# Reordering the steps of a two-layer spectral MLP pipeline on eight cores

## The chip, the cores and the metric

The kernel runs on the 8 cores of one Trainium2 chip (two dies, cores 0 to 3 and 4 to 7). The cores don't talk to each other: each has one batch entry, and each writes 8 of the 64 output images. The metric is the device time of the slowest core in microseconds (us). Engines are called PE (matrix), DVE (vector), ACT (scalar), POOL (GpSimd) and SP (the DMA queue).

## The reference, cut to what matters

Four layers in a row work on x of shape (2, 32, 128, 128). The first two are attention blocks in the Fourier domain, and both end in the same MLP, which is where the kernel is edited:

```python
attention = _inorm(projd + xa, norm_g[1], norm_b[1])
an = _inorm(attention, norm_g[2], norm_b[2])
m = _fno_layer(an, wM0, wM0s, bM0s, (H, W), (norm_g[3], norm_b[3]), act=True)
m = _fno_layer(m, wM1, wM1s, bM1s, (H, W), (norm_g[4], norm_b[4]), act=False)
output = _inorm(m, norm_g[5], norm_b[5]) + attention
```

`_inorm` takes mean and variance over one 128x128 image. `_fno_layer` is: a 2D real FFT, a product with weights on 64x33 modes, the inverse FFT, `_inorm` of that, plus a scaled copy of the input (the skip), and with `act=True` a GELU. Group norms stand between the layers. Layers three and four (a filtered up- and downsampling, and one more spectral convolution) aren't touched.

## The kernel before, in words

A core holds all 32 images of its batch entry, in 8 units of 4 images (`NU = 8`, 512 columns). In each of the two attention layers (`L`), the end of the attention and the MLP form one software pipeline, `for i in range(STEPS)` with 28 steps. Every engine runs through this loop by itself and in program order; semaphores tie them together. The MLP has 16 passes (`NM = 16`): m = 0 to 7 is the first spectral layer on units 0 to 7, m = 8 to 15 the second one. In step i, as far as the indices exist:

- PE, in this order: `ga` of m = i-3 (L1098, 4 matmuls, forward transform in y; it needs unit m of XA, or for m over 7 the GELU of unit m-8); `zi` (L1106) and `p` (L1115), the last inverse transforms of the attention; `gb` of m = i-4 (L1127, transform in x); the mean matmuls of an image-norm round (`pe_mean`, L333); `h` of m = i-9 (L1147, last inverse transform); the variance matmuls (`pe_var`, L339); `zc` of m = i-5 (L1162, first inverse transform); `first_moments` (L1079, L1081, L1083).
- ACT: copies of `zc` (L825), of `ga` (L833) and of `zi` (L839), then the GELU of unit i-10 (L843), then `h` scaled and shifted by the norm's factors into HH (L853, m = i-9), and at the end of the pipeline the last scaling (L864, 8 instructions for two units).
- DVE: `first_var` (L1474, L1476); the skip terms of unit i-10 (L1506, 4 instructions, between which `first_scale`, `minus_mean` and `first_offset` are put), or for the second spectral layer one 512-column skip (L1559) and the image statistics (L411, 4 instructions); `p` plus the residual into XA (L1567) with its statistics (L411); `first_stats` (L1438: 4 statistics over the rows of ZM, m = i-6); the two `product`s with the weights (L1463, L1465, m = i-4); between and after these the small operations `sum_of_halves`, `centred`, `squared` (L1444, L1447, L1451); the mean-to-variance part `dve_var_in` (L350 to L353), `plus_attention` (L1521, unit i-17) and `dve_var_out` (L362).
- POOL: the power -0.5 of the variances (`power`, L706), the sum and the negation of the products (L596, L721), and the last additions into XR (L730, 512 columns each).

The norm inside the first and second spectral layer ("first" rounds g = 0 to 7, one for two passes m, in steps 7, 9, ... 21) gets its statistics before the last inverse transform: the mean and the energy of ZM's rows are summed by PE over 66 partitions. A round starts in step i with `first_stats` of an odd m = i-6, and PE's `first_moments` closes the step; `first_var` on DVE and the power on POOL follow in step i+1, the factors in step i+2, where ACT uses them. "attention" and "again" rounds are in steps 5 and 9, "second" rounds in 20, 22, 24 and 26. `PE` runs 12 instructions for the 6 matmuls of `first_moments`:

```python
for odd in range(2):
    mm(bank[4][:, MEAN:MEAN + 8], column(C_MEAN), ...)
for odd in range(2):
    mm(bank[4][:, VAR:VAR + 8], column(C_POWER), ...)
for odd in range(2):
    last = mm(bank[4][:, VAR:VAR + 8], column(C_SPREAD), ...)
```

After the loop of a layer, `group_norm` on DVE waits for all of XR (L389 are its first statistics).

Of the kernel before, what the change touches and what calls it, by code (L numbers as in the profile page):

```python
# [40 lines left out]
C_POWER, C_SPREAD, C_MEAN, C_HALF = (C_EDGE + 258 + i for i in range(4))  # L41
NCONST = C_EDGE + 262
# [19 lines left out]
def shape_constants():  # L62
# [39 lines left out]
    t[:, C_POWER], t[:, C_SPREAD] = weight / 2, weight / 128  # L102
# [34 lines left out]
def build(nc, io):  # L137
# [6 lines left out]
    with ctx:  # L144
# [90 lines left out]
        HH = GG  # L235
# [146 lines left out]
        def group_norm(dve, k):  # L382

            if k == 3:
                dve.wait_ge(S["x2_done"], NU)
            elif k >= 1:
                dve.wait_ge(S["x_done"], 4 * k)
# [206 lines left out]
        def _(gp):  # L594
# [29 lines left out]
            for L in range(NL):  # L624
# [83 lines left out]
                for i in range(STEPS):  # L708
                    for kind, k in powers(i):
                        if kind == "first":  # L710
                            power(L, kind, k)
# [10 lines left out]
                    for kind, k in powers(i):  # L722
                        if kind != "first":
# [10 lines left out]
            gp.wait_ge(S["x_done"], 8)  # L734
# [20 lines left out]
        def _(act):  # L755
            act.wait_ge(S["eps_set"], 1)
            for L in range(NL):
# [60 lines left out]
                for i in range(STEPS):  # L818
                    if 0 <= i - AHEAD - 3 < NM:
# [7 lines left out]
                        last.then_inc(S["zc_ready"], 1)  # L827
                    if 0 <= i - AHEAD < NM:
# [5 lines left out]
                    if i < NU:  # L834
                        k = L * NU + i
                        act.wait_ge(S["zi_psum"], k + 1)
                        if i >= 2:
                            act.wait_ge(S["p_psum"], k - 1)
                        nc.scalar.activation(sb[0:66, ZC + 512 * (i % 2):ZC + 512 * (i % 2) + 512], bank[4][0:66, :], ACT.Copy).then_inc(S["zi_ready"], 1)  # L839
                    if 0 <= i - AHEAD - 7 < NU:  # L840
                        u = i - AHEAD - 7
                        act.wait_ge(S["pre_gelu"], L * NU + u + 1)
                        nc.scalar.activation(sb[:, FF + 512 * u:FF + 512 * u + 512], sb[:, HH + 512 * u:HH + 512 * u + 512], ACT.Gelu).then_inc(S["gelu_ready"], 1)  # L843
                    if 0 <= i - AHEAD - 6 < NM:
# [10 lines left out]
                        last.then_inc(S["h_ready"], 1)  # L855
                    if second_round(i - 1) is not None:
# [61 lines left out]
        def _(pe):  # L918
# [3 lines left out]
            for L in range(NL):  # L922
# [145 lines left out]
                def first_moments(g):  # L1068
# [7 lines left out]
                    st = ST + 192 + 48 * (g % 2)  # L1076
                    column = lambda c: at(CST + c, [[0, 128]], 0, 66)
                    for odd in range(2):
                        mm(bank[4][:, MEAN:MEAN + 8], column(C_MEAN), at(st + 1 + 3 * odd, [[6, 8]], 0, 66), start=odd == 0, stop=odd == 1)  # L1079
                    for odd in range(2):  # L1080
                        mm(bank[4][:, VAR:VAR + 8], column(C_POWER), at(VS + 80 + odd, [[2, 8]], 0, 66), start=odd == 0, stop=False)  # L1081
                    for odd in range(2):
                        last = mm(bank[4][:, VAR:VAR + 8], column(C_SPREAD), at(st + 2 + 3 * odd, [[6, 8]], 0, 66), start=False, stop=odd == 1)  # L1083
                    last.then_inc(S["first_psum"], 1)

                for i in range(STEPS):
                    if 0 <= i - AHEAD < NM:
                        m = i - AHEAD
                        k = L * NM + m
                        if m < NU:  # L1090
                            pe.wait_ge(S["p_used"], NU * L + m + 1)
                        else:
                            pe.wait_ge(S["gelu_ready"], NU * L + m - NU + 1)
                        if m >= 1:
# [651 lines left out]
```

## Time and profile before

| | |
|---|---|
| median of three runs | 1083.75 us (1080.32 to 1084.41) |
| profiled execution, its own time | 1084.75 us |
| its span on core 0, the slowest | 1083.0 us |
| spans of the eight cores | 1067.3 to 1083.0 us |
| PE, DVE, ACT, POOL busy | 74, 55, 24, 36% of the span |
| pipeline of layer 1 on core 0 | 218.5 to 362.1 us |
| pipeline of layer 2 on core 0 | 562.9 to 705.4 us |

The profile is of one execution and one core. A "chain" is the path of work that ended last, followed back from the end. "Idle before" an instruction is time its engine waited, with the instruction that released it. The granted clock is given as a share of full speed: 1.00 is 2.4 GHz and 0.50 is 1.2 GHz.

### The profile page before, as it was taken

Reading aid. Unit: us, or ns where it says so; the run is one execution under the profiler, and the core shown is the slowest. Engines: PE = TensorE matmul, PEld = TensorE weight load, DVE = VectorE, ACT = ScalarE, POOL = GpSimd, SP = SyncE. Lnnn points to the kernel's source line nnn. Section 1 sums busy time; section 2 is a strip of 40 time slices with the busy share of each in tenths; the row PEclk is TensorE's granted clock in tenths of the full one; section 3 lists DMA queues with packets and bytes.
Section 4 is the critical chain, followed back from the end, with each engine's and each line's share of the span. In section 5 each row is a group of like instructions: output and inputs, shape, how many; then the busy total and the mean of one; then the engine's idle time right before and its main releaser. Section 6 shows DMA issues by size and latency. Waiting matters only on the chain.

```text
span 1083.0 us, 20875 instructions; the slowest of 8 cores (1067.3 to 1083.0 us)
## 1 busy us (share of the span) xinstructions
PE 803.3 (74%) x8508; PEld 582.5 (54%) x8508; DVE 590.8 (55%) x1585; ACT 263.1 (24%) x639; POOL 391.9 (36%) x514
## 2 busy tenths in 40 slices
PE   0257799989995128889999998408499999379656
PEld 0254566688885116575668887303144434259554
DVE  3857678835677585848965568681011211614332
ACT  0012112222655203101223375501011111063000
POOL 5853258814444892407852444520000000310000
PEclk9986899988885558789999697558799999689888
DMA  7047101120000006621100000049721200045871
GB/s 209 1 98 104 52 24 49 32 68 2 2 2 0 0 1 123 80 52 38 47 19 2 2 2 1 0 105 224 167 62 49 69 28 2 0 79 114 165 134 28
DMA packets 84524, 60.48 MB, mean 56 GB/s; under 512 B 49032, under 2 KB 69676, under 8 KB 84300
## 3 DMA queue, kind: packets, MB, share of 16 engines
q1 hardware_dynamic: 84429, 59.14, 25.2%
q8 instruction: 68, 1.11, 0.5%
q14 instruction: 27, 0.22, 0.1%
HBM read 47.30 MB, written 8.86 MB: 52 GB/s over the span
## 4 chain that ended last, share of the span: by engine, by line
PE 58%; DVE 26%; issue 4%; SPq 3%; ACT 3%; DMA 3%; POOL 2%; DVEq 0%; ACTq 0%
PE bank L1177 5%; PE bank L1061 5%; PE bank L1195 4%; PE bank L1028 4%; PE bank L1272 3%; PE bank L1098 3%; PE bank L1254 3%; DVE columns L416 3%; DVE low_columns L411 3%; PE bank L1006 3%; PE bank L1040 2%; DVE low_columns L389 2%; PE bank L986 2%; SPq L564 2%; DVE columns L1363 2%
## 5 line engine op out<-in xcount | busy, mean ns | idle before, releaser
L694 POOL TENSOR_TENSOR columns<-columns 128x128 f32<-128x128 f32 (+1 forms) x272 | 121.2, 448 | 75.9 <-DVE columns L1413 74.0
L1413 DVE TENSOR_TENSOR columns<-bank,columns 128x384 f32<-128x384 f32 (+1 forms) x272 | 126.4, 536 | 17.4 <-PE bank L1028 17.2
L1177 PE MATMUL bank<-x_rows,up_mats 120*128 120x512 f32 x160 | 79.3, 640 | 34.6 <-DMA x_rows<-scratch_x 34.6
L1615 DVE SCALAR_TENSOR_TENSOR columns<-bank,columns 128x512 f32<-128x512 f32 x40 | 26.1, 688 | 144.5 <-ACT columns L878 144.5
L596 POOL TENSOR_TENSOR columns<-columns 128x132 f32<-128x132 f32 (+4 forms) x76 | 60.2, 793 | 112.6 <-DVE columns L1465 101.0
L333 PE MATMUL bank<-low_columns 128*128 128x8 f32 (+2 forms) x72 | 16.9, 356 | 101.5 <-DVE low_columns L389 53.5
L750 POOL MEMSET columns<- 128x12544 f32 x1 | 10.6, 10552 | 208.7 <-DVE low_columns L1620 208.7
L706 POOL TENSOR_TENSOR low_columns<-low_columns 128x8 f32<-128x8 f32 (+1 forms) x32 | 65.8, 2056 | 22.4 <-DVE low_columns L362 14.4
L1177 PEld LDWEIGHTS bank<-x_rows,up_mats 120*128 120x128 f32 x160 | 30.4, 201 | 77.6 <-issue 61.8
L333 PEld LDWEIGHTS bank<-low_columns 128*128 128x128 f32 x72 | 15.3, 295 | 103.2 <-DVE low_columns L411 49.0
L1028 PE MATMUL bank<-columns,low_columns 96*128 96x384 bf16 (+1 forms) x272 | 64.4, 334 | 6.3 <-DVE columns L1413 2.0
L1061 PE MATMUL bank<-columns 128*32 128x128 f32 (+1 forms) x1632 | 58.7, 278 | 0.7 <-POOL columns L694 0.7
L853 ACT ACTIVATE columns<-bank,low_columns 128x128 f32<-128x128 f32 x128 | 48.1, 456 | 39.4 <-PE bank L1147 39.2
L1363 DVE TENSOR_TENSOR columns<-columns,bank 128x1024 f32<-128x1024 f32 x44 | 50.4, 1212 | 10.6 <-PE bank L986 10.6
L878 ACT ACTIVATE columns<-bank 128x512 f32<-128x512 f32 x40 | 22.1, 599 | 116.0 <-PE bank L1182 116.0
L1195 PE MATMUL bank<-columns 128*32 128x512 f32 x448 | 49.9, 594 | 0.0
L1061 PEld LDWEIGHTS bank<-columns 128*32 128x32 f32 x1632 | 40.4, 111 | 13.8 <-ACT columns L814 9.2
L1147 PE MATMUL bank<-low_columns,columns 66*128 66x128 f32 x256 | 46.9, 340 | 0.0
L1028 PEld LDWEIGHTS bank<-columns,low_columns 96*128 96x128 bf16 x272 | 21.8, 99 | 41.5 <-DVE columns L1413 35.6
L1098 PE MATMUL bank<-low_columns,columns 128*128 128x128 f32 x256 | 43.3, 322 | 0.0
L986 PE MATMUL bank<-columns 128*32 128x256 f32 x432 | 33.1, 457 | 12.6 <-DVE columns L1363 12.3
L1147 PEld LDWEIGHTS bank<-low_columns,columns 66*128 66x128 f32 x256 | 40.3, 239 | 2.1 <-issue 0.7
(203 smaller groups left out, 1646.0 us busy)
## 6 DMA issues: line engine op xcount, KB each, us to landing
x_rows<-scratch_x SPq DMA_DIRECT2D x24, 418.8 KB
columns<-in_w3r SPq DMA_DIRECT2D x12, 520.0 KB, 11.0
columns<-in_w3i SPq DMA_DIRECT2D x12, 520.0 KB, 12.8
columns<-scratch_xb SPq DMA_DIRECT2D x32, 192.0 KB
scratch_xn<-columns SPq DMA_DIRECT2D x2, 2048.0 KB, 9.6
columns<-scratch_xn SPq DMA_DIRECT2D x8, 512.0 KB, 10.3
low_columns<-in_w3r SPq DMA_DIRECT2D x4, 520.0 KB, 10.7
low_columns<-in_w3i SPq DMA_DIRECT2D x4, 520.0 KB, 12.0
```

The source lines that it names most:

```text
L596: link(nc.gpsimd.tensor_tensor(o, a, b_, op), gp, "pool")
L694: nc.gpsimd.tensor_tensor(form(1), form(0), form(1), add).then_inc(S["comb_ready"], 1)
L706: nc.gpsimd.tensor_tensor(r, r, at(ROOT, [[0, n]]), ALU.pow).then_inc(S["rstd_ready"], 1)
L986: last = mm(bank[4][32 * r:32 * r + 32, 0:256], at(X2 + NI * (tf + j), [[1, 32]]), sb[:, o:o + 256], start=j + f == 0, stop=j == KJ - 1 an ...
L1028: mm(bank[REP[r]][:, 0:3 * KY * nk], sb[0:96, SEL:SEL + 512].bitcast(bf16)[:, 128 * c:128 * c + 128], moving, start=True, stop=True).then_ ...
L1061: last = mm(bank[3 + 3 * (kk % 2)][32 * r:32 * r + 32, n * part:n * part + n], sb[:, at_ + 32 * c:at_ + 32 * c + 32], at(BX + 384 * (k % N ...
L1098: last = mm(bank[0][:, 128 * j:128 * j + 128], sb[:, o:o + 128], cst(C_FA, 128), start=True, stop=True)
L1147: last = mm(bank[(3, 5)[m % 2]][:, 128 * j:128 * j + 128], sb[0:66, o:o + 128], cst(C_D, 128, 0, 66), start=True, stop=True)
L1177: mm(bank[k % 4][:, :], up_mats[0:3 * RX, 128 * shifts:128 * shifts + 128], at_part(x_rows, BLK * (k % (2 * NB)) + 3 * shifts, [[NP_, 4], ...
L1195: last = mm(bank[4][32 * block_:32 * block_ + RY, :], back(1 if block_ == 0 else 0, dq), at(o, [[NP_, 4], [1, W]]), start=dq == 0, stop=dq ...
L1363: last = v.tensor_tensor(at(ZZ + 3072 * (k % 2) + 1024 * f, [[32, 32], [1, 32]]), at(X2 + NI * (j + KJ * f), [[0, 32], [1, 32]]), pat(j // ...
L1413: v.tensor_tensor(sb[:, o:o + n], bank[(0, 1, 2, 7)[c % 4]][:, 0:n], sb[:, x:x + n], mult).then_inc(S["bx_ready"], 1)
```

## The change

Five things are edited, all in the pipeline's loop.

1. DVE: in each step `first_stats` stands ahead of the skip terms, and waits for the copy of `zc` first. `first_scale`, `minus_mean`, `first_offset` are put between its four instructions; `sum_of_halves`, `centred`, `squared` and a new `spread` between the four skip terms. `product` moves behind the addition and `dve_var_in`. `dve_var_out` (and with it the power on POOL) of an attention or second round moves from the end of step i to the start of step i+1, `second_factors` to the end of step i+1.
2. `first_moments`: `spread` adds the rows' own variances on DVE, and the mean is taken from the sums that `sum_of_halves` has made, so 3 matmuls are left of 6.
3. PE: `ga` moves behind `gb`, the mean matmuls ahead of `gb`, the variance matmuls behind `zc`.
4. ACT: `zi` copy ahead of the `ga` copy, GELU behind the scaling of `h`. POOL: all powers but "again" stand ahead of the products' sum.
5. The last of the eight additions into XR is done by DVE, not by POOL.

```diff
@@ first_moments (PE)
-                    st = ST + 192 + 48 * (g % 2)
                     column = lambda c: at(CST + c, [[0, 128]], 0, 66)
+                    mm(bank[4][:, MEAN:MEAN + 8], column(C_MEAN), at(QQ + 32, [[1, 8]], 0, 66), start=True, stop=True)
                     for odd in range(2):
-                        mm(bank[4][:, MEAN:MEAN + 8], column(C_MEAN), at(st + 1 + 3 * odd, [[6, 8]], 0, 66), start=odd == 0, stop=odd == 1)
-                    for odd in range(2):
-                        mm(bank[4][:, VAR:VAR + 8], column(C_POWER), at(VS + 80 + odd, [[2, 8]], 0, 66), start=odd == 0, stop=False)
-                    for odd in range(2):
-                        last = mm(bank[4][:, VAR:VAR + 8], column(C_SPREAD), at(st + 2 + 3 * odd, [[6, 8]], 0, 66), start=False, stop=odd == 1)
+                        last = mm(bank[4][:, VAR:VAR + 8], column(C_POWER), at(VS + 80 + odd, [[2, 8]], 0, 66), start=odd == 0, stop=odd == 1)
@@ powers (POOL: the order)
-            kinds = (("first", first_round(i - 1)), ("again", attention_round(i - 1)), ("attention", attention_round(i)), ("second", second_round(i)))
+            kinds = (("first", first_round(i - 1)), ("attention", attention_round(i - 1)), ("second", second_round(i - 1)), ("again", attention_round(i - 1)))
@@ last additions (POOL)
-                        for k in (2 * second_round(i - 1), 2 * second_round(i - 1) + 1):
+                        q = second_round(i - 1)
+                        for k in (2 * q, 2 * q + 1)[:2 if q < NU // 2 - 1 else 1]:
@@ DVE, new function
+                def spread(st):
+                    v.scalar_tensor_tensor(at(VS + 80, two, 0, 66), at(st + 2, [[6, 8], [3, 2]], 0, 66), 1 / 64, at(VS + 80, two, 0, 66), mult, add).then_inc(S["first_in"], 1)
@@ DVE, the head of a step
+                    if moved_hf is not None:
+                        dve.wait_ge(S["var_ready"], rounds["rstd"] + 1)
+                        v.tensor_copy(col(AV + 16 * moved_hf, 16), bank[7][:, VAR + 16 * moved_hf:VAR + 16 * moved_hf + 16])
+                        dve_var_out(dve, 16, 16 * moved_hf)
+                    if measured is not None:
+                        dve_var_out(dve, 8, 48 + 8 * (measured % 2))
+                    n = i - AHEAD - 3
+                    stats = 0 <= n < NM
+                    if stats:
+                        dve.wait_ge(S["zc_ready"], L * NM + n + 1)
+                    if ready is not None:
+                        scale = first_scale(ready)
+                    if stats:
+                        first_stats(n, 0)
+                        first_stats(n, 1)
...
+                    m, st = i - AHEAD - 7, ST + 192 + 48 * (n // 2 % 2)
+                    skips, odd = 0 <= m < NU, stats and n % 2 == 1
                     if skips:
                         dve.wait_ge(S["h_ready"], L * NM + m + 1)
+                        skip_term(m, 0)
+                    if odd:
+                        after(taken)
+                        halves = sum_of_halves(st)
+                    if skips:
+                        skip_term(m, 1)
...
@@ DVE, the end of a step
+                    if 0 <= i - AHEAD - 1 < NM:
+                        product(i - AHEAD - 1)
+                    if moved_hf is not None:
+                        dve.wait_ge(S["rstd_ready"], power_of(L, "attention", moved_hf))
+                        attention_again(16 * moved_hf)
+                    if further is not None:
+                        dve.wait_ge(S["rstd_ready"], power_of(L, "again", further))
+                        next_factors(16 * further)
+                    if measured is not None:
+                        second_factors(measured)
                     if 0 <= i - AHEAD - 14 < NU:
                         plus_attention(i - AHEAD - 14)
@@ DVE, behind the loop
+                k = NU - 1
+                dve.wait_ge(S["out_ready"], NU * (L + 1))
+                v.tensor_tensor(col(XR + 512 * k, 512), col(XR + 512 * k, 512), col(HH + 512 * k, 512), add).then_inc(S["x_done"], 1)
```

The moved blocks of PE and ACT are the same lines in another place.

## Rows read from the trace of the kernel before

**Rows 1.** The page's first line.

```profile
span 1083.0 us, 20875 instructions; the slowest of 8 cores (1067.3 to 1083.0 us)
```

**Rows 2.** PE in windows: stretch, length, busy (instructions), granted clock, DMA share, GB/s.

```profile
253.00:258.00 5.00, 5.00 (x25) 0.50 0.00 0
...
283.00:288.00 5.00, 5.00 (x44) 0.59 0.01 3
```

**Rows 3.** PE's timeline, layer 1: start, us, instruction, and idle before it.

```profile
238.67 0.62 PE L339 MATMUL bank<-low_columns 128*128 128x16 f32 x4 [1.74 <-DVE low_columns L353]
...
252.78 0.85 PE L1079 MATMUL bank<-low_columns 66*128 66x8 f32 x4 [1.86 <-DVE low_columns L1451]
```

**Rows 4.** The chain in layer 1, fill and steady steps: start, us, what.

```profile
226.97 0.89 PE bank L1098 x8
...
228.73 0.89 PE bank L1115 x8
...
250.91 0.77 DVE low_columns L1438 x4
...
279.08 0.99 PE bank L1098 x8
...
291.15 0.99 PE bank L1098 x8
292.14 0.62 PE bank L1127 x16
292.76 1.09 PE bank L1147 x8
293.85 1.03 PE bank L1162 x16
...
298.74 0.61 PE bank L1079 x4
...
300.25 0.99 PE bank L1098 x8
```

**Rows 5.** The chain in layer 2: steps 3 and 12.

```profile
571.26 0.89 PE bank L1098 x8
...
626.01 0.99 PE bank L1098 x8
```

**Rows 6.** ACT's timeline, layer 1.

```profile
270.91 1.28 ACT L843 ACT_TABLE_LOAD   x1
...
301.77 0.62 ACT L843 ACTIVATE columns<-columns 128x512 f32<-128x512 f32 x1
302.99 1.50 ACT L853 ACTIVATE columns<-bank,low_columns 128x128 f32<-128x128 f32 x4 [0.60 <-PE bank L1147]
304.37 0.65 ACT L825 ACTIVATE columns<-bank 66x256 f32<-66x256 f32 x2
```

**Rows 7.** DVE's timeline, layer 1: the four skip terms.

```profile
279.27 1.13 DVE L1506 SCALAR_TENSOR_TENSOR columns<-columns,low_columns 128x128 f32<-128x128 f32 x4
```

**Rows 8.** POOL's timeline, layer 1: a power of 16 columns.

```profile
267.18 2.92 POOL L706 TENSOR_TENSOR low_columns<-low_columns 128x16 f32<-128x16 f32 x1 [1.26 <-DVE low_columns L362]
```

**Rows 9.** The chain in layer 1, the drain of the pipeline.

```profile
309.01 0.46 PE bank L1083 x4
...
347.66 1.66 POOL low_columns L706
...
350.24 0.67 DVE columns L1559
...
351.86 1.04 PE bank L333 x4
...
353.65 1.03 PE bank L339 x4
...
357.57 3.19 ACT columns L864 x8
360.83 1.27 POOL low_columns L730
```

More of the change, by code:

```diff
@@ L40 @@
 C_COS, C_SIN = C_EDGE + 2, C_EDGE + 130
-C_POWER, C_SPREAD, C_MEAN, C_HALF = (C_EDGE + 258 + i for i in range(4))
-NCONST = C_EDGE + 262
+C_POWER, C_MEAN, C_HALF = (C_EDGE + 258 + i for i in range(3))
+NCONST = C_EDGE + 261
 TAPS = 12
@@ L386, in group_norm @@
             elif k >= 1:
[L387 removed]
+                dve.wait_ge(S["x_done"], 5 * k)
             for g in range(32):
@@ L709, in _ @@
                     for kind, k in powers(i):
-                        if kind == "first":
+                        if kind != "again":
                             power(L, kind, k)
@@ new lines, in _ @@
+                    stats = 0 <= n < NM
[6 more added lines that the diff above has]
+                        first_stats(n, 1)
+                    if ready is not None:
+                        after(scale)
+                        mean = minus_mean(ready)
+                    if stats:
+                        first_stats(n, 2)
+                        taken = first_stats(n, 3)
@@ L1552, in _ @@
+                    if odd:
[3 more added lines that the diff above has]
+                        skip_term(m, 1)
+                    if odd:
+                        after(halves)
+                        centre = centred(st)
+                    if skips:
+                        skip_term(m, 2)
+                    if odd:
+                        after(centre)
+                        square = squared()
                     if skips:
@@ L1553, in _ @@
                         skip_term(m, 3).then_inc(S["pre_gelu"], 1)
-                    if second_round(i - 1) is not None:
-                        second_factors(second_round(i - 1))
+                    if odd:
+                        after(square)
+                        spread(st)
                     if NU <= m < NM:
@@ L1571, in _ @@
                             last.then_inc(S["stats_taken"], 1)
-                    m, p = i - AHEAD - 3, i - AHEAD - 1
-                    taken = first_stats(m) if 0 <= m < NM else None
-                    if 0 <= p < NM:
-                        product(p, 0)
-                    if taken is not None:
-                        st = ST + 192 + 48 * (m // 2 % 2)
-                        after(taken)
-                        halves = sum_of_halves(st)
-                    if 0 <= p < NM:
-                        product(p, 1)
-                    if taken is not None:
-                        after(halves)
-                        after(centred(st))
-                        squared()
-                    if again is not None:
-                        dve.wait_ge(S["rstd_ready"], power_of(L, "attention", again))
-                        attention_again(16 * again)
-                    if further is not None:
-                        dve.wait_ge(S["rstd_ready"], power_of(L, "again", further))
-                        next_factors(16 * further)
                     if hf is not None:
```

129 lines of the change are left out of this document (52 added, 77 removed).

## The prediction

> **What bounds the kernel now.** I read the page first, then the clock in windows, the timelines of PE, DVE, ACT and POOL through layer 1, and the chain in both layers. The change lives in two stretches of some 143 us each, out of 1083 [rows 1]. In both the chain passes through several engines, so the question is what the last wait of each step is. The pipeline has three parts.
>
> *Fill, steps 0 to 11.* PE is short of work twice because DVE does the small operations last in its step: it waits 1.74 us for the attention round's `dve_var_in` and 1.86 us for `squared` of round 0 [rows 3]. The second wait is plain in the chain: the four row statistics end at 251.7 and PE starts at 252.78, with the two products and three small operations between [rows 3, 4]. After each such hole the granted clock falls: it is 0.50, that is 1.2 GHz, at 253 to 258 and 0.59 at 283 to 288 [rows 2]. So a hole costs more than itself.
>
> *Steady steps, 12 to 17.* Two steps take 9.10 us at full clock (291.15 to 300.25), and 12.07 us when a half-clock phase falls into them (279.08 to 291.15) [rows 4]. PE is busy nearly throughout.
>
> *Drain, steps 18 to 27.* From 309.47 to 362.10, 52.6 us [rows 9]. DVE, PE and POOL take turns: mean 1.04, variance 1.03, power 1.66, factors (349.32 to 350.24) 0.9, and only then the 512-column skip.
>
> **The fill, part by part.** With the statistics first, their input (the copy of `zc`, made at the start of ACT's step) is there long before PE ends the step. `first_in` then comes some 2 us earlier in step 7, and nothing late replaces it: DVE's load in step 7 is about 5.0 us (statistics 0.8; four small operations in a row 0.95, an estimate from the 1.1 us that three and the products take now between 251.7 and 252.78; addition with its statistics as the 512-column skip with its own, 1.55; products 0.4; the six operations of `next_factors` at 0.2 to 0.25 each 1.35) against 4.9 of PE. The attention round's variance moves behind `zc` (1.03) and `ga` and `gb` move behind the mean, which covers DVE's 0.8 to 0.9 us of `dve_var_in`. Both holes go. If PE then doesn't starve from 226.97 on, its time for steps 3 to 11 is a sum of groups at full clock [rows 4]: `zi` 5 and `p` 6 times 0.89 = 9.8; `ga` 9 x 0.99 = 8.9; `gb` 8 x 0.62 = 5.0; `h` 3 x 1.09 = 3.3; `zc` 7 x 1.03 = 7.2; mean and variance 4 x 0.6 = 2.4 [rows 3]; `first_moments` 3 x 0.75, half of the 1.51 us from 298.74 to 300.25, = 2.3. Together 38.9 us.
>
> Two new waits come on top. (a) GELU now stands behind the scaling of `h`. In step 10 the first one needs its table: from the end of `h`, 1.38 (four scalings, 302.99 to 304.37) + 1.28 + 0.6 = 3.3 us, against 1.03 + 0.62 = 1.65 that PE still has before `ga` of m = 8: PE waits 1.7 us [rows 4, 6]. (b) In step 10 POOL does the power of round 1 (about 2.0), then the attention power (2.92 [rows 8]), where before the latter ran in step 9. DVE's `attention_again` waits for it in the same step, some 2.4 us, and starts step 11 late; that reaches PE as about 0.7 us. Queued behind POOL's power is the products' sum of m = 6, which `zc` in step 11 just gets in time. So steps 3 to 11 take 41.3 us. Layer 1: 226.97 + 41.3 = 268.3 against 279.08, a gain of 10.8. Layer 2: 571.26 + 41.3 = 612.6 against 626.01, a gain of 13.4 [rows 5].
>
> The 1.7 us hole is as large as those after which the clock fell, so I charge one half-clock phase per layer at the price of the slow pair, 12.07 - 9.10 = 3.0 us [rows 4]. Layer 1 pays such a pair already, so its gain stays 10.8; layer 2's becomes 10.4. **Sum 21.2 us.** Bounds: no phase at all, +6; every pair of steady steps in one, below.
>
> **Steady steps.** PE's own work falls from 9.1 to 2 x (1.09 + 0.62 + 1.09 + 1.03) + 0.75 = 8.4 us for two steps. But the new order on ACT closes a loop: `gb` 0.62, `ga` 1.09, `h` 1.09, scaling 1.38, GELU 0.6 behind it, only then the copy of `zc` 0.65 for the next step [rows 4, 6], the four statistics with three small operations about 1.15, then four skip terms 1.13 [rows 7] with the small ones and `spread` 1.6, `first_moments` 0.75, and with 0.2 for the hand-overs this is 9.1 us. What the three dropped matmuls give (0.75 on the path) is taken by the later copy. I put the steady steps at no gain. Bounds: 8.4 (PE alone, +2.1 a layer) and 9.6 (small operations not hidden by their neighbours, -1.5 a layer).
>
> **Drain.** The power of a second round now runs beside the 512-column skip and its statistics, instead of ahead of them. From the start of step 18, with skip and statistics 1.55 [rows 4, 9], `first_stats` 0.8, small operations not hidden 0.95, `dve_var_in` 0.7 (352.90 to 353.65 [rows 9]), factors 0.9, four `plus_attention` 1.1 (as the skip terms [rows 7]) and products 0.4, DVE ends step 18 at 4.5 (0.7 of it the wait for the copy), 19 at 9.9, 20 at 14.2, 21 at 19.9, 22 at 23.3. Now a queue bites: POOL stands in step 21's two additions until ACT has finished the 3.19 us of scaling, so the power of round 7 starts at 23.3 and `first_scale` waits about 1.8; step 23 ends at 29.4, 24 at 33.1, 25 at 36.0. Again POOL: the additions of round 2 wait for ACT (to 39.2) and end at 40.5, so the last power ends at 42.2, factors 43.1, ACT 46.3, and DVE's addition 0.7 instead of POOL's 1.27 [rows 9]: 47.0. Against 52.6 plus the 0.15 from PE's step start to 309.47 this gives 5.7 us a layer, **11.4 in both**. Without the queueing behind the additions it would be 2.4 + 1.8 more each; with POOL and DVE slowing each other at each addition perhaps 1.5 less.
>
> **Sum:** 21.2 + 0 + 11.4 = 32.6 us. The profiled execution took 1084.75, so 1052.1; the median is 1.0 below it: 1051. What follows each pipeline, `group_norm` on DVE, waits for XR alone and starts earlier by the same amount. The constant that goes from the tables costs nothing.
>
> **Rivals.**
>
> *A. No half-clock phase* of the kind at 253 to 258 [rows 2]. The fill has no hole before step 11, and a single one may not be enough. Then 6.0 us more and some of the 8.4 bound: 1051 - 6 - 4 = 1041. For it: PE is busy end to end from 226.97 to step 10. Against: a hole of 1.86 was followed by 0.50. Chance 0.18.
>
> *B. The clock swings.* In the steady loop PE now waits twice per pair, about 0.7 of 9.1 us, where it hardly waits now. There are three pairs a layer, and one is charged already. If the other four take the slow pair's 12.07 [rows 4], that is 4 x 3.0 = 12 us; if steps 10 and 11 are another such pair in each layer, 2 x 3.0 = 6 more: 1051 + 18 = 1069. The Trainium skill, page "TensorE: Matmul & The Clock Gate", section "A second HAM failure mode: psum-queue depth-cycling", says that small idle gaps between matmul groups can make the clock go back and forth between half and full; by that rule the time would be this 1069 and not the 1051 of the rows; the low clock behind the holes agrees in kind, the full clock of the pair at 291 doesn't. Against the case: the steady pairs already hold 1.5 us of tiny matmuls each and run at full speed. Chance 0.20.
>
> *C. Half clock throughout the steady steps* (the other side). At half of the clock the groups of a pair take twice their 8.4 us, 16.8 instead of 9.1: 7.7 more [rows 4]. For six pairs that is 46 us, less the 6 charged already: 1091, slower. It decides from the fifth such pair on (32.6 / 7.7). Against: at half speed PE is busy without a hole, and now it is back at full clock by 291 after it was at 0.59 between 283 and 288 [rows 2, 4]. Chance 0.04.
>
> *D. The change doesn't do what it says in the fill:* the statistics come first, but `first_in` is held by something else (the copy of `zc` behind ACT's other work, or DVE a step behind). Then the holes of 1.74 and 1.86 and the slow clock behind them stay, and only the drain and the halved matmuls pay: 11.4 + 6 x 0.75 = 16: 1068. For it: DVE's load in steps 7 to 9 is that of PE. Against: no GELU is ahead of the copy there. Chance 0.08.
>
> **How the numbers follow.** The forecast as it stands, 1051 within 1045 to 1059, has chance 0.50. Leaving out C, and what of B lies above, the range is 1039 to 1071. About 0.5% (5 us) is what a measurement of this kernel can tell from no change. All cases but C and the far ends of B and D are beyond it: faster 0.92, same 0.04, slower 0.04.
>
> **What would show the steps right or wrong.** In the changed kernel's PE timeline: no idle ahead of `pe_var` in step 5 nor of `first_moments` in step 7; clock 1.00 up to step 10; step 12 on PE starts about 49.8 us after the first `zi`, where it was 60.5; a wait of about 1.7 us for ACT's GELU ahead of the ninth `ga`; two steady steps near 9.1 us with waits on DVE ahead of `first_moments` and on GELU ahead of `ga`. In the drain: DVE waiting for POOL in step 23, the last power starting when an addition ends, and the stretch from step 18 to the last addition near 47 us. The prediction is wrong if the clock stays at 0.50 in the steady steps, if DVE and not ACT turns out the last in the fill, or if a small operation of DVE costs its full latency between two others.

## The result, and the profile after

The changed kernel takes 1037.12 us (median of four runs) against 1084.03 for the kernel before in the same session. The ratio of the two is 0.957, with a 95% interval of 0.9541 to 0.960. The forecast was 1051 with a range of 1039 to 1071. The direction was right and the size was not: the gain is 47 us, not 33, and the time lies below the range. Medians are of all executions, ratios only of those in which neither die's clock was disturbed, so for some kernels further down a median and its ratio don't fit each other.

The page's first line after, which answers to [rows 1]:

```profile
span 1036.3 us, 20701 instructions; the slowest of 8 cores (1024.3 to 1036.3 us)
```

I cut each core's span at the first `zi` of a pipeline and at the first instruction of L389 (the group norm's statistics) behind it. In us, the slowest core of each profiled execution and the mean over its eight cores:

| | slowest before (core 0) | slowest after (core 7) | saved | mean before | mean after | saved |
|---|---|---|---|---|---|---|
| up to pipeline 1 | 218.5 | 217.8 | 0.7 | 217.8 | 216.9 | 0.9 |
| pipeline 1 | 143.6 | 128.6 | 15.0 | 142.5 | 124.5 | 18.0 |
| between the pipelines | 200.7 | 193.5 | 7.2 | 199.5 | 192.4 | 7.1 |
| pipeline 2 | 142.5 | 123.5 | 19.1 | 142.1 | 122.3 | 19.8 |
| behind it | 377.6 | 373.0 | 4.6 | 373.5 | 372.9 | 0.6 |
| span | 1083.0 | 1036.3 | 46.7 | 1075.3 | 1029.0 | 46.3 |

The forecast had 32.6 in the pipelines and nothing elsewhere. The usual pair of pipelines after is 123.6 and 122.2 (core 0), against 143.6 and 142.5 on the same core. The windows of PE on core 0 at the same distance behind the first `zi` as the two of [rows 2] have full clock (stretch, length, busy, granted clock, DMA share, GB/s):

```profile
250.30:255.30 5.00, 5.00 (x66) 1.00 0.02 5
280.30:285.30 5.00, 4.91 (x61) 1.00 0.01 3
```

The same reading over the whole of pipeline 1 on core 0, before and then after. Before, three stretches of the fill and the steady steps are at half clock, 20 us together; after there is none from 7 us behind the first `zi` to the drain. The drain runs at half clock in both, with PE busy about half of the time:

```profile
239.40:242.70 3.30, 3.30 (x24) 0.50 0.00 0
253.10:263.20 10.10, 10.10 (x65) 0.50 0.01 2
280.40:287.00 6.60, 6.60 (x46) 0.50 0.00 0
318.00:362.00 44.00, 24.65 (x112) 0.50 0.00 1
```

```profile
223.20:301.50 78.30, 73.27 (x880) 1.00 0.01 2
301.80:339.30 37.50, 18.05 (x82) 0.50 0.00 1
```

PE's timeline of core 0 in layer 1. In place of the holes of [rows 3] there is one of that size, ahead of the ninth `ga`; step 12 starts at 265.19, 49.4 us behind the first `zi`; the steady steps lie between 265.19 and 291.45, 8.75 us a pair where [rows 4] have 9.10 and 12.07:

```profile
215.83 1.55 PE L1090 MATMUL bank<-low_columns,columns 128*66 128x128 f32 x8 [0.38 <-ACT columns L802]
...
261.23 1.16 PE L1131 MATMUL bank<-low_columns,columns 128*128 128x128 f32 x8 [1.89 <-ACT columns L856]
...
265.19 0.69 PE L1117 MATMUL bank<-low_columns,columns 128*64 128x66 f32 x16
...
278.70 1.16 PE L1131 MATMUL bank<-low_columns,columns 128*128 128x128 f32 x8 [0.47 <-ACT columns L856]
...
290.69 0.39 PE L1078 MATMUL bank<-low_columns 66*128 66x8 f32 x2 [0.20 <-DVE low_columns L1449]
...
291.45 0.69 PE L1117 MATMUL bank<-low_columns,columns 128*64 128x66 f32 x16
```

DVE's timeline of core 0: the wait for the attention power in step 10, and in the drain those for the power of round 7 and for the last power, then the addition and the group norm:

```profile
260.35 0.42 DVE L374 TENSOR_SCALAR low_columns<-low_columns 128x16 f32<-128x16 f32 x1 [2.67 <-POOL low_columns L706]
...
316.70 0.23 DVE L1483 TENSOR_SCALAR low_columns<-low_columns 128x8 f32<-128x8 f32 x1 [0.94 <-POOL low_columns L706]
...
334.55 0.23 DVE L374 TENSOR_SCALAR low_columns<-low_columns 128x8 f32<-128x8 f32 x1 [4.33 <-POOL low_columns L706]
...
338.70 0.69 DVE L1613 TENSOR_TENSOR low_columns<-low_columns,columns 128x512 f32<-128x512 f32 x1 [3.25 <-ACT columns L865]
```

The drain, step 18 to the end of that addition, is 48.0 us (291.45 to 339.4) where [rows 9] have 52.6.

In layer 1 of cores 2 and 7, and in no other of the 16 pipelines, the hole at the ninth `ga` was followed by half a clock. Core 7's timeline and PE in windows are shown first; there it ended before the steady pair at 280.9, and this pipeline took 5.0 us more than core 0's:

```profile
263.61 1.77 PE L1131 MATMUL bank<-low_columns,columns 128*128 128x128 f32 x8 [1.90 <-ACT columns L856]
```

```profile
262.00:264.00 2.00, 0.39 (x3) 0.99 0.00 0
264.00:266.00 2.00, 2.00 (x11) 0.50 0.04 8
...
270.00:272.00 2.00, 2.00 (x21) 0.50 0.00 0
```

Core 2 has the same hole, 1.89 us up to 256.36, and a shorter stretch (pipeline 125.5 us):

```profile
260.00:262.00 2.00, 2.00 (x16) 0.50 0.00 0
```

Between the pipelines, on core 1, stands the attention's "scores" stage (L986 before). It took 27.7 us there before and 23.1 after. PE in windows, before and then after: full load at 0.50 against full load at 1.00.

```profile
435.50:437.50 2.00, 2.00 (x16) 0.50 1.70 127
...
445.50:447.50 2.00, 2.00 (x17) 0.50 0.37 84
```

```profile
415.00:417.00 2.00, 2.00 (x18) 0.50 1.15 123
417.00:419.00 2.00, 2.00 (x23) 1.00 1.70 124
```

### The profile page after: what moved, and what is told of

The parts are those of the page before. It is cut to its first block, busy times and chain, and to the rows that moved or that the text cites. A ratio compares the mean times of both kernels' runs of the same rounds, so it can differ in the third digit from the quotient of the medians.

```text
span 1036.3 us, 20701 instructions; the slowest of 8 cores (1024.3 to 1036.3 us)
## 1 busy us (share of the span) xinstructions
PE 756.2 (73%) x8412; PEld 543.1 (52%) x8412; DVE 590.0 (57%) x1603; ACT 263.0 (25%) x639; POOL 388.0 (37%) x512
## 4 chain that ended last, share of the span: by engine, by line
PE 54%; DVE 27%; ACT 6%; issue 4%; SPq 3%; DMA 3%; POOL 2%; DVEq 0%; ACTq 0%
PE bank L1174 5%; PE bank L1062 5%; PE bank L1192 4%; PE bank L1029 4%; DVE columns L1360 3%; DVE columns L416 3%; PE bank L1269 3%; PE bank L1251 3%; PE bank L1007 3%; PE bank L1131 3%; PE bank L1041 3%; DVE low_columns L389 2%; SPq L564 2%; DVE low_columns L411 2%; DMA x_rows<-scratch_x 2%
## 5 line engine op out<-in xcount | busy, mean ns | idle before, releaser
L1410 DVE TENSOR_TENSOR columns<-bank,columns 128x384 f32<-128x384 f32 (+1 forms) x272 | 126.3, 536 | 16.5 <-PE bank L1029 16.4
L1621 DVE SCALAR_TENSOR_TENSOR columns<-bank,columns 128x512 f32<-128x512 f32 x40 | 26.1, 688 | 141.0 <-ACT columns L879 141.0
L596 POOL TENSOR_TENSOR columns<-columns 128x132 f32<-128x132 f32 (+4 forms) x76 | 62.3, 820 | 101.4 <-DVE columns L1460 91.5
L1144 PE MATMUL bank<-low_columns,columns 66*128 66x128 f32 x256 | 43.6, 325 | 0.0
L1029 PEld LDWEIGHTS bank<-columns,low_columns 96*128 96x128 bf16 x272 | 21.7, 99 | 41.1 <-DVE columns L1410 35.3
L1131 PE MATMUL bank<-low_columns,columns 128*128 128x128 f32 x256 | 38.4, 295 | 6.3 <-ACT columns L856 6.2
L411 DVE BATCH_NORM_STATS2 low_columns<-columns 128x6 f32<-128x128 f32 x192 | 40.5, 279 | 1.2
L987 PE MATMUL bank<-columns 128*32 128x256 f32 x432 | 30.5, 424 | 14.2 <-DVE columns L1360 14.0
## 6 DMA issues: line engine op xcount, KB each, us to landing
columns<-in_w3i SPq DMA_DIRECT2D x12, 520.0 KB, 13.4
low_columns<-in_w3i SPq DMA_DIRECT2D x4, 520.0 KB, 13.4
```

Source lines behind the costliest of these rows:

```text
L411: last = nc.vector.bn_stats(sb[:, st + 6 * j:st + 6 * j + 6], sb[:, src + n * 128:src + n * 128 + 128])
L596: link(nc.gpsimd.tensor_tensor(o, a, b_, op), gp, "pool")
L1029: mm(bank[REP[r]][:, 0:3 * KY * nk], sb[0:96, SEL:SEL + 512].bitcast(bf16)[:, 128 * c:128 * c + 128], moving, start=True, stop=True).then_ ...
L1131: last = mm(bank[0][:, 128 * j:128 * j + 128], sb[:, o:o + 128], cst(C_FA, 128), start=True, stop=True)
L1410: v.tensor_tensor(sb[:, o:o + n], bank[(0, 1, 2, 7)[c % 4]][:, 0:n], sb[:, x:x + n], mult).then_inc(S["bx_ready"], 1)
```

## The experiments

The theory after the result was: (T) the parts do what the forecast said; what was missed is time at half clock, which is gained and lost in steps, in the pipelines and in the scores stage. The rival: some edit is worth more by its own work. All ratios are to the kernel before. The times of pipelines and of the scores stage are those of one profiled execution of each kernel, over its eight cores.

### One part taken back from the changed kernel

**Six small matmuls again.** `spread` is gone, and `first_moments` has its old text.

```diff
-                    mm(bank[4][:, MEAN:MEAN + 8], column(C_MEAN), at(QQ + 32, [[1, 8]], 0, 66), start=True, stop=True)
+                    for odd in range(2):
+                        mm(bank[4][:, MEAN:MEAN + 8], column(C_MEAN), at(st + 1 + 3 * odd, [[6, 8]], 0, 66), ...)
```

> The changed kernel with the six small matmuls of first_moments again and without spread. Theory 1: those matmuls are on the path, in the fill on PE and in the steady steps in the loop of ACT, DVE and PE. The three come back at about 0.7 us a round at full clock, six of the eight rounds of a layer count: 8 to 10 us, so 1046. The two steady steps take 9.4 us instead of 8.7. Theory 2: PE waits in this loop anyway and hides them: under 3 us, two steady steps stay at 8.7.

1060.99 us, ratio 0.977 (0.9717 to 0.9824); pipelines 126.3 to 131.7 and 126.7 to 135.0, scores 27.6 to 28.5 on seven cores. So 24 us by the medians and 22 by the ratios, where neither theory had more than 10. The direct price is 2.7 us a layer (126.3 on the quickest core for 123.6; a steady pair is 9.2 on core 0, for 8.75). The rest lies in longer stretches at half clock, in the pipelines and in the scores stage: cores 1, 4 and 5, at 135.0 in layer 2, have 0.50 from 42 to 66 us behind the first `zi`.

**GELU ahead of the scaling.**

```diff
+                    (GELU of unit i-10)
                     (scaling of h, m = i-9)
-                    (GELU of unit i-10)
```

> The changed kernel with the GELU ahead of the scaling of h on ACT again. Theory 1: the position of the GELU made the wait ahead of the ninth ga (1.9 us) and the waits of 0.47 us in each pair of steady steps; they go, and 3 to 6 us with them: 1032. Theory 2: with the statistics first, the skip terms come late in DVE's step, so a GELU ahead of the scaling makes the scaling and the next copy wait for them; two steady steps take over 10 us instead of 8.7, and the time rises by 8 us or more.

1051.95, ratio 0.9677 (0.9643 to 0.9711), 15 us slower: pipelines 126.3 to 129.0 and 124.6 to 129.0, scores 28.4 on most cores. GELU behind the scaling is a gain, as theory 2 had it. On core 0 the old order makes PE wait 1.73 us for `spread` at 265.8 and again 0.58 and 1.13 in the steady steps, where a pair takes 9.8 us. The way there is that of theory 2: ScalarE's GELU waits for the late skip terms, the scaling and the copy of `zc` stand behind it, and VectorE waits for that copy (the timelines of ACT and of DVE; L844 is the GELU, L826 the copy):

```profile
286.89 0.63 ACT L844 ACTIVATE columns<-columns 128x512 f32<-128x512 f32 x1 [1.76 <-DVE columns L1501]
```

```profile
289.48 0.87 DVE L1433 BATCH_NORM_STATS2 low_columns<-columns 66x6 f32<-66x128 f32 x4 [1.43 <-ACT columns L826]
```

**TensorE's old order.**

```diff
+                    (ga)
                     (zi, p)
-                    (mean)
                     (gb)
-                    (ga)
+                    (mean)
                     (h)
+                    (variance)
                     (zc)
-                    (variance)
```

> The changed kernel with PE's old order (ga first, the means behind gb, the variances ahead of zc). Theory 1: zc, gb and ga behind the mean cover the variance part of DVE; without them PE waits some 0.9 us in steps 5 and 9 and in the second rounds, and ga waits 0.6 us longer for GELU in each step: 6 to 10 us more, 1045. Theory 2: statistics first and the old order are enough, as DVE and ACT set the pace: under 3 us.

1080.38, ratio 0.9937 (0.9896 to 0.9978): 43 of the 47 us are gone by the medians and 40 by the ratios, far more than the 6 to 10 of theory 1. Pipelines are 135.4 to 146.3 and 133.0 to 140.8. The longest stretch at half clock with a busy PE in the study is here, on five of the eight cores. PE's timeline and its windows on core 3:

```profile
264.85 2.08 PE L1095 MATMUL bank<-low_columns,columns 128*128 128x128 f32 x8 [2.51 <-ACT columns L856]
```

```profile
266.00:270.00 4.00, 4.00 (x31) 0.50 0.02 4
...
290.00:294.00 4.00, 4.00 (x30) 0.50 0.00 0
294.00:298.00 4.00, 3.79 (x26) 0.50 0.00 0
298.00:302.00 4.00, 3.68 (x48) 0.96 0.00 0
```

and the timeline of core 7 in the same execution, with the same hole, where the next steady steps are at full clock (1.16 us for the eight matmuls):

```profile
266.27 2.07 PE L1095 MATMUL bank<-low_columns,columns 128*128 128x128 f32 x8 [2.51 <-ACT columns L856]
...
277.62 1.16 PE L1095 MATMUL bank<-low_columns,columns 128*128 128x128 f32 x8 [1.08 <-ACT columns L856]
```

So half a clock can last through nearly all steady steps with PE busy nearly throughout, which is the mechanism of rival C; and the same program does it on five cores and not on the others. Not all of the cost is this stretch: cores 5 and 7 don't have it, and their pipelines are still 135.4 us, 12 to 13 more than in the changed kernel, with steady pairs of 9.96 us.

**Variances and powers late**, at the end of the step as before.

```diff
-            kinds = (("first", first_round(i - 1)), ("attention", attention_round(i - 1)), ("second", second_round(i - 1)), ("again", attention_round(i - 1)))
+            kinds = (("first", first_round(i - 1)), ("again", attention_round(i - 1)), ("attention", attention_round(i)), ("second", second_round(i)))
...
+                    if second_round(i) is not None:
+                        dve_var_out(dve, 8, 48 + 8 * (q % 2))
```

> The changed kernel with dve_var_out, second_factors and POOL's powers where they were (attention and second rounds). Theory 1: the drain loses what the power beside the skip had given, about 4.5 us a layer; in the fill the attention power runs a step earlier, so the wait of DVE for it in step 10 goes (about 1 us back): 7 to 9 us more, 1045. Theory 2: POOL's order (powers behind the additions) already takes most of it back, and the change is under 3 us.

1045.11, ratio 0.962 (0.9582 to 0.9657), the time of theory 1 but not its places. Most pipelines are 124.8 and 124.5, so 1.2 and 2.3 us and not 4.5 a layer. The scores stage, 25.5 to 28.5 where it was 23, has 3.3 more on the mean over the cores.

**The last addition on GpSimd.**

```diff
-                        for k in (2 * q, 2 * q + 1)[:2 if q < NU // 2 - 1 else 1]:
+                        for k in (2 * q, 2 * q + 1):
```

> The changed kernel with the last addition on POOL again. Theory 1: 1.27 us of POOL instead of 0.70 of DVE at the end of each layer, and nothing else: 1.2 us more, 1038, with the pipeline 0.6 us longer on each core. Theory 2: starting the next layer 0.6 us later moves it against PE's clock, and the scores stage behind the pipeline goes from 23.1 to 25.5 or 28.4 us on some cores: 1040 to 1044.

1043.12, ratio 0.9612 (0.9594 to 0.9629), as theory 2 had it. Pipeline 1 is 124.2 to 124.3, so 0.6 us a layer is its own price; scores were 23.0 on three cores, 25.5 on four and 28.5 on one.

### Built up from the kernel before

**The new order of DVE alone** (of the change's first part, `first_stats` ahead, its interleaving and `product` behind; nothing else).

> Only DVE's new order and its interleaving, everything else (PE, ACT, POOL order, six matmuls, variances late, last addition on POOL) as before. Theory 1 (the prediction's: the statistics close the two holes of the fill and the rest follows the clock): 8 to 10 us a layer in the pipelines, 1064. Theory 2 (PE's order is what counts, as putting it back alone cost more than 25 us): the row statistics come early, but PE still waits for the GELU and the variances and stays at half clock in the steady steps; 0 to 8 us in all, 1078.

1063.26, ratio 0.9808 (0.9789 to 0.9827); pipelines 133.3 to 136.0 and 129.9 to 134.1. This is theory 1: 8 to 9 us a layer.

**TensorE's new order alone**, and **statistics and order together.**

The edit is the reverse of the one shown for TensorE's old order, in the kernel before and in the kernel of only the statistics.

> The kernel before with the new order of TensorE alone (ga behind gb, mean ahead of gb, variance behind zc); VectorE, ScalarE and GpSimd as before. Putting the old order back into the changed kernel cost 43 us. T1: the order is worth little without the early statistics, because first_in still comes behind the products: 0 to 10 us gained, 1074 to 1084, pipelines 139 to 144. T2: the order by itself removes the holes of the fill and the clock phases behind them: 25 us or more gained, below 1059, pipelines below 132.

1084.74, ratio 0.9992 (0.9967 to 1.0018): nothing. Pipelines 141.0 to 143.7 and 137.7 to 148.0.

> VectorE's statistics first with its interleaving, and TensorE's new order; six small matmuls, ScalarE's order, the variances and the last addition as before. The statistics alone gave 1063. T1: both together carry most of the 47 us because neither hole of the fill is left: 1050 to 1056, pipelines 129 to 131. T2: the small matmuls still bring back the clock phases in the steady steps, as in the kernel with six small matmuls (1061): 1060 to 1066.

1070.29, ratio 0.9863 (0.983 to 0.9895): slower than the statistics alone, and outside what both theories said. Pipelines 133.9 to 138.2 and 131.4 to 137.3. In the timeline of PE the new order has holes of its own when ScalarE keeps the old one: the next `zi` waits for the copy of the last one, which stands behind the copy of a now later `ga`. No run adds ScalarE's order alone, so that it would close them is argued and not shown (core 4, where L1094 is `zi`):

```profile
230.46 1.09 PE L1094 MATMUL bank<-low_columns,columns 128*66 128x128 f32 x8 [1.17 <-ACT columns L840]
235.32 1.09 PE L1094 MATMUL bank<-low_columns,columns 128*66 128x128 f32 x8 [1.17 <-ACT columns L840]
...
271.92 0.61 PE L1080 MATMUL bank<-low_columns 66*128 66x8 f32 x4 [1.10 <-DVE low_columns L1450]
```

By the ratios the order of PE is worth nothing, costs 6 us, or is worth 40, depending on what stands around it: the parts can't be added up.

### The waits that the forecast priced in the fill and the drain

**The table early.** A GELU of one column in step 5 loads the table.

```diff
+                    if i == AHEAD + 2:
+                        nc.scalar.activation(sb[:, GLU:GLU + 1], sb[:, EPSC:EPSC + 1], ACT.Gelu)
```

> The changed kernel with a one-column GELU on ACT in step 5, whose only use is to load the table while ACT is idle. Theory 1: 1.28 us of the wait of 1.9 ahead of the ninth ga go; what follows starts earlier until DVE's wait for POOL in step 10 (2.7 us) binds: 0.5 to 1.3 us a layer, and fewer half-clock phases: 1034. Theory 2: DVE, late by its wait for POOL, sets step 11 anyway: no change.

1036.82, ratio 0.9562 (0.9526 to 0.9598), pipeline 1 at 123.4. The hole of 1.89 shrinks to 0.47, and PE waits 1.38 for `spread` a step later instead, since DVE still waits 2.67 for the attention power. Pipeline 2 was 127.2 on three cores, with 0.50 from 49 to 59 us behind its first `zi`, so a stretch at half clock also comes without the 1.9 us hole.

**The additions two steps later on GpSimd**, so that no power stands behind one that waits for ScalarE.

```diff
-                    if second_round(i - 1) is not None:
+                    if second_round(i - 3) is not None:
...
+                additions(NU // 2 - 1)
```

> The changed kernel with POOL's additions of a second round two steps later, behind the next powers. Theory 1: the queue behind the additions costs what the trace shows, 0.9 us ahead of the last first_scale and 2.7 us ahead of the last power (it starts at 339.8 and could at 337.1): about 3.5 us a layer, pipeline 120 instead of 123.6, 1030 if nothing is given back. Theory 2: the additions then run beside other instructions of DVE and slow them; under 1 us a layer.

Ratio 0.9562 (0.954 to 0.9584), median 1066.36; pipelines 123.3 to 123.4 and 122.0 on most cores, 0.2 us less each. The power did come 2.2 us earlier. DVE's timeline shows where it went (the first two lines answer to 334.55 above):

```profile
331.09 1.22 DVE L374 TENSOR_SCALAR low_columns<-low_columns 128x8 f32<-128x8 f32 x1 [1.76 <-POOL low_columns L706]
332.34 1.18 DVE L375 SCALAR_TENSOR_TENSOR low_columns<-low_columns 128x8 f32<-128x8 f32 x1
333.56 0.23 DVE L377 TENSOR_SCALAR low_columns<-low_columns 128x8 f32<-128x8 f32 x1
```

GpSimd's two additions (331.02 to 333.50) run beside them, and each of the two small operations takes 1.2 us instead of 0.2. That is theory 2.

**Both.**

> The changed kernel with both edits that were neutral alone: the GELU's table is loaded in step 5 by a GELU of one column, and the additions on GpSimd stand two steps later. Theory 1: the two waits of the fill are parallel to others and the additions cost nothing, so it stays at 1037 within 2 and the pipelines at 123.5 and 122.2. Theory 2: the table and the additions each hide behind the other (the hole at the ninth ga and the one at the additions end at the same time), so together they give 1.5 us a layer: 1034.

1034.38, ratio 0.954 (0.9521 to 0.9559), pipelines 123.2 and 121.8 on most cores: 0.4 a layer, not theory 2's 1.5. It is the lowest median of the study, and its interval overlaps that of the changed kernel.

### What lies between the pipelines

**A delay**, in the kernel before and in the changed one: eight or twelve linked statistics of four elements ahead of the group norm's own, which took 2.6 (0.30 each and the hand-overs) and 3.9 us.

```diff
+            if k == 1:
+                for _ in range(8):
+                    link(nc.vector.bn_stats(sb[:, SPARE:SPARE + 6], at(XR, [[128, NI], [1, 4]])), dve, "dve")
```

> The kernel before, with eight more linked bn_stats of 4 elements on VectorE at the start of the group norm behind pipeline 1 (about 0.2 us each in a row, so some 1.6 to 2 us that nothing hides). It does no other work. Theory T1: the 5 us that the scores stage lost in the changed kernel (23.1 us, before 27.7 to 28.5 on seven cores) is only where the rise of TensorE's clock falls, and a shift alone moves it: on several cores the stage becomes 23.0 or 25.5 instead of 27.7 to 28.5, and the time is 1084 + 2 - 5 = 1081 if it does so on the slowest cores, 1086 if only on some. T2: the stage is shorter because of something the change does (less work left over from the pipeline, other queues): the stage stays 27.7 to 28.5 on seven cores, and the time is 1086.

Ratio 1.0063 (1.0011 to 1.0114). Scores 28.4 to 28.7 on seven cores and 25.7 on one: no gain, as T2 said.

> The same with twelve, 2.4 to 3 us. T1: the set of cores with a scores stage of 23.0, 25.5 or 28.4 us is another one again than with eight; 1087 if none is short, 1082 if the slowest are. T2: 27.7 to 28.5 on seven cores and 1087.

1085.44, ratio 1.0002 (0.9982 to 1.0022). Scores 23.0 on two cores, 25.6 or 25.7 on three, 28.4 or 28.5 on three. PE in windows on core 0 (28.4 us) and then on core 4 (23.0 us):

```profile
436.00:440.00 4.00, 4.00 (x27) 0.50 1.20 179
440.00:444.00 4.00, 4.00 (x31) 0.50 0.55 120
```

```profile
434.00:438.00 4.00, 3.23 (x29) 0.57 1.64 123
438.00:442.00 4.00, 4.00 (x49) 1.00 1.12 172
```

This is the 5 us, in a kernel that has none of the change. T1 holds. The stage's length goes with how far the half clock reaches into it: about 3 us on the cores with 23.0, 9 on those with 25.6, and 15 to 18 on those with 28.4.

> The changed kernel, with the same eight at the same place. T1: the scores stage, 23.0 to 23.1 us on all cores in the changed kernel, becomes 25.5 or 28.4 us on some of them; the time is 1037 + 2 and up to 5 more, 1039 to 1044. T2: it stays at 23.0 on all cores, 1039. At two pipelines unchanged (123.6 and 122.2) both.

1041.93, ratio 0.9593 (0.955 to 0.9635): scores 28.5 on three cores, 23.0 on five. T1 again.

The delays also showed something that neither theory had: the time from the group norm to the scores, mostly 73.0 us before, was 70.3 or 70.4 on four cores with eight delays (73.6 to 74.0 on the other four) and 68.6 to 69.5 on all with twelve. DVE's 32 scalings of an image behind the group norm, in the kernel before and three us later on core 3:

```profile
L416 DVE TENSOR_SCALAR columns<-columns,low_columns 128x128 f32<-128x128 f32 x32 | 15.2, 572 | 0.0
```

```profile
L421 DVE TENSOR_SCALAR columns<-columns,low_columns 128x128 f32<-128x128 f32 x32 | 12.3, 471 | 0.0
```

GpSimd works on its share of the next stage from its last addition on. Call its lead the time from the start of this work to the group norm's first own statistics. The lead was 0.1 us before, 1.0 after (GpSimd has one addition less), 4.0 with twelve delays; the scalings started 34.8, 34.4 and 33.4 us behind the group norm. With eight delays all cores have a lead of 2.7 us and scalings of 534 ns, so the lead doesn't explain why four of them are 3 us quicker to the scores than the other four.

**Two additions on VectorE**, on top of "both" above, gives that lead without a delay.

```diff
-                k = NU - 1
-                dve.wait_ge(S["out_ready"], NU * (L + 1))
+                for k in (NU - 2, NU - 1):
+                    dve.wait_ge(S["out_ready"], NU * L + k + 1)
```

> The kernel with the table early and the additions late (1034), and VectorE does the last two additions of a layer, GpSimd six. GpSimd then starts its own work for the next stage some 2.2 us ahead of the group norm instead of 1.0. A delay of VectorE by 2.6 or 2.9 us against GpSimd shortened the first 50 us behind the pipeline by 2.5 and 4.3 us, because the two slow each other down less. T1: that lead decides: the time from the group norm to the scores, 71.5 to 72 us, falls by 1 to 2 us in the layer where this work follows, 1032 to 1033. T2: nothing, 1034.

1036.16, ratio 0.954 (0.9506 to 0.9574). The lead is 4.5 us, the scalings take 12.3, and from the group norm to the scores it is 68.8 to 69.2, 2.7 less: T1 for that stretch. The lead is larger than the 2.2 us expected, as was the delay of twelve: 3.9 us and not 2.9. The time doesn't show it, because the scores stage was 25.6 or 25.7 on four cores.

## Why the prediction was wrong

By its steps, us a layer as on core 0 (layer 1, layer 2), which had no stretch at half clock between the first 7 us and the drain:

- *Both holes of the fill go.* Right. The clock was at 1.00 up to step 10 only from 7 us behind the first `zi` on.
- *Steps 3 to 11 take 41.3 us; gains 10.8 and 13.4.* Nearly right: they take 41.1 in both layers, and step 12 starts 49.4 and 48.2 us behind the first `zi`, forecast 49.8; gains 11.2 and 14.9. Of layer 2's surplus, 1.2 lies ahead of step 3, where the half clock at the start of the pipeline was shorter than before; the forecast let it stand. The table's hole was forecast as 1.7 and is 1.89, the wait for the attention power 2.4 and is 2.67. Their prices were right only together: with the hole gone, the power held PE as long.
- *One half-clock phase is charged to each layer, 3.0 us.* **This step failed.** Of the 16 pipelines (8 cores, 2 layers) 14 show none behind the hole; layer 1 of cores 2 and 7 does. On core 0 it was 6.0 us of the miss. Its reason, that a hole of the size after which the clock fell will let it fall again, doesn't hold: the same 1.9 us hole had a phase behind it in layer 1 on cores 2 and 7 and none on the six others, and with it gone (table early) phases still occurred. Rival A had the mechanism, with 0.18, and its 1041 is still above the measured time.
- *Steady steps 9.1 us, no gain.* Mis-sized: 8.75 a pair. The loop over GELU and the copy exists: PE waits 0.47 in front of `ga` in the second and third pair, 0.20 in front of `first_moments` in the third, and 0.35 in front of `gb` in the first. The loop's sum was 0.35 too large; which of its terms had it wasn't worked out. That is 1.05 a layer, 2.1 in both. The 8.4 bound wasn't reached.
- *Drain 47.0, gain 5.7 a layer.* 48.0 and 47.7: 4.8 and 4.4, so 2.2 less in both. The two queueings behind additions are there, the wait of round 7 with 0.94 for 1.8. Part of the rest is in the forecast's own aside on DVE and POOL slowing each other: on core 0 four `plus_attention` beside an addition took 2.06 us where they take 1.05 alone.
- *Everything behind a pipeline starts earlier by the same amount.* **This failed too**, and it is the largest term: 7.1 us between the pipelines on the mean. 4.6 is the scores stage, 27.7 to 23.1 on the mean, whose lengths (mostly near 23.0, 25.5 or 28.4) come by where the clock's rise falls in it; the delays moved it without any other edit, in the kernel before and in the changed one. 0.4 is GpSimd's longer lead. About 2 us lie in other places, 1.1 of them in PE's idle time in the middle of the transform behind the group norm (1.74 us before, 0.68 after, core 1); they weren't traced to a cause.
- *Clock on the slowest core.* The slowest core after had a phase in layer 1, as charged, and its pipelines gave 34.1 us for the 32.6 forecast; there the miss is nearly all outside the pipelines. Over the cores, 37.8 of 46.3 is in the pipelines.

Sum for core 0's pipelines: 32.6 + 6.0 + 2.1 + 1.9 (fill) - 2.2 = 40.4, measured 20.0 + 20.3. Rival B lost, but not its idea: by the Trainium skill, page "TensorE: Matmul & The Clock Gate", section "A second HAM failure mode: psum-queue depth-cycling", small gaps let the clock go back and forth. The changed kernel, with gaps of 0.35, 0.47, and 0.47 with 0.20 in its three pairs, stayed at 1.00, so the rule gave no loss here; the kernel with TensorE's old order kept full clock with gaps of 0.32 and 1.08 in each pair on core 7, and had half a clock for 33 us on core 3 with gaps of 0.21 alone. So the gaps of the steady steps didn't decide. Against rival C, given 0.04, the forecast held that PE is busy at half speed and was back at full clock by 291. The 33 us show that a busy PE isn't given its clock back at once, so that argument was too strong.

What stays open: why two cores with the same holes at the same place differ. Shown is that they do, in nearly every kernel here, and that it goes with where the clock's changes lie against the pipeline's start. In layer 1 of cores 2 and 7 of the changed kernel the clock first fell 1.8 us behind the first `zi`; in the 14 pipelines without a later stretch it fell 0 to 0.8 or 2.1 to 2.2 us behind it, or not at all. With TensorE's old order, the five cores on which it first rose 7.1 to 7.3 us behind the first `zi` of layer 1 are those with the 33 us, at 146.3; cores 5 and 7, with the rise at 7.5, take 135.4. No run moved this point alone, so it is a match and not yet a cause.

## What to carry to other kernels

When several engines pass work around a loop, an order belongs to all of them: the same new order of TensorE was worth nothing alone, cost 6 us beside half of its partners and some 40 us when taken out of the whole. Sum the instructions for the forecast, but give the clock a term of its own with chances, and let it reach past the edited stretch: a delay of 4 us ahead of it moved an untouched stage by 5 us on some cores. Compare a stage over all cores before giving its change to an edit; if one program already shows both lengths on its cores, it need not be the edit.

## What the hardware showed that was not expected

- The granted clock of PE stayed at 0.50 for 33 us with PE busy nearly throughout (265 to 298, TensorE's old order, core 3).
- The scores stage takes 23.0, 25.6 or 28.4 us in one program and one execution, on different cores (the kernel before, three us later).
- Small DVE operations beside a GpSimd addition of 512 columns: 1.22 and 1.18 us for 0.23 and 0.17. Scalings of 128 columns beside GpSimd's work: 572 ns on the mean with a lead of 0.1 or 1.0 us, 471 with 4.0. The Trainium skill, page "Advanced Engine Details and Errata", section "GPSIMD Details", says that GpSimd shares a read and a write interface with VectorE and conflicts with operations of two inputs or in a two-port mode; the rows agree in kind for the one of 1.18, which has two inputs; in which mode those with one input ran no row shows.
- Removing a wait for GpSimd can put the next operations beside its work: 2.2 us of wait gone, 2.0 us of slower operations back.
